# Softmax attention of 16 heads: maxima over two banks at once, maxima split before they are turned, two heads to an output slot, weighing in two pieces

### Which function is being tuned?

```python
def causal(x, W_dq, W_uq, W_dkv, W_uk, W_uv, W_o):        # the first of the two, 16 heads of 8
    Q, K, V = (heads of x @ W_dq @ W_uq), (x @ W_dkv @ W_uk), (x @ W_dkv @ W_uv)
    scores = jnp.einsum('bqhd,bkhd->bhqk', Q, K) / math.sqrt(D_K)
    causal = jnp.tril(jnp.ones((Sx, Sx), dtype=bool))
    scores = jnp.where(causal, scores, -jnp.inf)
    attn = jax.nn.softmax(scores, axis=-1)
    out = jnp.einsum('bhqk,bkhd->bqhd', attn, V).reshape(Bx, Sx, N_HEADS * D_K)
    return out @ W_o

def _mha(x, wi, bi, wo, bo):                              # the second, no mask
    q, k, v = (heads(t) for t in jnp.split(x @ wi.T + bi, 3, axis=-1))
    scores = jnp.einsum('bhqd,bhkd->bhqk', q, k) / jnp.sqrt(jnp.asarray(hd, x.dtype))
    attn = jax.nn.softmax(scores, axis=-1)
    o = jnp.einsum('bhqk,bhkd->bhqd', attn, v)
    o = o.transpose(0, 2, 1, 3).reshape(B, S, D)
    return o @ wo.T + bo
```

### Which lines change?

- The scores for the maxima go into two pairs of banks instead of two single banks. One VectorE reduction takes a pair (1024 elements a partition) and writes the negated maxima. Without the mask a pair is two heads. With the mask a half of the heads is three pairs: two with the masked diagonal blocks of four heads each, one with the unmasked far blocks of eight heads; a last small operation joins the far and near maxima. The columns that TensorE computes per head stay the same.
- GpSimd splits the maxima into three bf16 parts while the queries are still on the partitions; TensorE turns all 48 columns at once in bf16 and ScalarE copies them out in one operation.
- GpSimd lays the values out in slots of 32 columns, of which one head of a pair uses 0 to 8 and the other 16 to 24, so that two heads share a slot of the output bank; eight heads are weighed into the bank before it is copied, turned and divided.
- The weighing of four heads is issued in two pieces, one per 128 keys, one head step apart.
- The keys-on-partition scores have two banks instead of three, and with the mask their 384 columns lie side by side, so that one exponential takes them.
- The transposes of sums, maxima and outputs and the projection share one bank.

```diff
+            SW = SEQ + P if causal else TPB * SEQ
+            UNITS = s["mx"].per
...
+            def head(h):
+                g, j = h // HG, h % HG
+                return 8 * (g // 2) + 2 * j + g % 2
...
-                mx = sb(f"{tag}_mx", [P, NH, TPB], stack=st)
-                nm = sb(f"{tag}_nm", [P, TPB, NH], stack=st)
-                mpart = sb(f"{tag}_mpart", [NH, 3, SEQ], BF16, stack=st)
-                mrest = sb(f"{tag}_mrest", [NH, SEQ], stack=st)
-                pt = [sb(f"{tag}_pt{n}", [P, HG, TPB, SEQ], stack=st) for n in range(2)]
-                sums = [sb(f"{tag}_sums{n}", [P, SEQ], stack=st) for n in range(2)]
-                rec = sb(f"{tag}_rec", [P, TPB, HG], stack=st)
+                vp = [sb(f"{tag}_vp{n}", [P, TPB, NH, 32], stack=st) for n in range(2)]
+                nm = [sb(f"{tag}_nm{n}", [P, NH, TPB], stack=st) for n in range(2)]
+                mpart = sb(f"{tag}_mpart", [P, TPB, 3, NH], BF16, stack=st)
+                mrest = sb(f"{tag}_mrest", [P, TPB, NH], stack=st)
+                mT = sb(f"{tag}_mT", [3 * NH, SEQ], BF16, stack=st)
+                pt = [sb(f"{tag}_pt{n}", [P, HG, SW], stack=st) for n in range(2)]
+                sums = [sb(f"{tag}_sums{n}", [P, SEQ], stack=st) for n in range(BLOCKS)]
+                rec = sb(f"{tag}_rec", [P, TPB, 8], stack=st)
                 on = sb(f"{tag}_on", [P, TPB, NH, HD], stack=st)
                 oT = sb(f"{tag}_oT", [P, SEQ], stack=st)
+                identb = sb(f"{tag}_identb", [P, P], BF16, stack=st)
+                zero = sb(f"{tag}_zero", [P, 1], stack=st)
                 if causal:
+                    far = [sb(f"{tag}_far{n}", [P, NH], stack=st) for n in range(2)]
                     msk = sb(f"{tag}_msk", [P, 3 * P], stack=st)
                     mskb = sb(f"{tag}_mskb", [P, 3 * P], BF16, stack=st)
-                ps_1 = bank(f"{tag}_ps_1", st, 2)
-                ps_2 = bank(f"{tag}_ps_2", st, 3)
-                ps_o = bank(f"{tag}_ps_o", st)
-                ps_s = bank(f"{tag}_ps_s", st)
-                ps_m = bank(f"{tag}_ps_m", st)
+                ps_1 = bank(f"{tag}_ps_1", st, 4)
+                ps_2 = bank(f"{tag}_ps_2", st, 2)
+                ps_of = bank(f"{tag}_ps_o", st)
+                ps_mf = bank(f"{tag}_ps_m", st)
+                ps_o, ps_m = ps_of[:, 0, 0:SEQ], ps_mf[:, 0, 0:SEQ]
...
-                                sp.wait_ge(*at("mlo", b + 1, 1))
+                                sp.wait_ge(*at("mc", b + 1, 1))
                                 sp.wait_ge(*at("min", b + 1, 0))
-                                sp.dma_start(m_parts.rearrange("a h t -> h a t"), mpart[:, :, :]).then_inc(s["mout"].sem, 16)
+                                sp.dma_start(m_parts.rearrange("a h t -> (a h) t"), mT[:, :]).then_inc(s["mout"].sem, 16)
                                 sp.wait_ge(*at("mout", b + 1, 16))
                                 sp.dma_start(sq[ahead(u, r, 1)[0]][KR:KM, :, :], m_parts).then_inc(s["min"].sem, 16)
...
-                        def maximum(b, h):
-                            dve.wait_ge(*at("s1", b, h + 1))
-                            if h == 0:
-                                dve.wait_ge(*at("nm", b, 0))
-                            sv = ps_1[:, h % 2, :].rearrange("p (q k) -> p q k", q=TPB)
-                            if causal:
-                                dve.tensor_reduce(mx[:, h, 0:1], sv[:, 0, 0:P], AX, ALU.max)
-                                dve.tensor_reduce(mx[:, h, 1:2], sv[:, 1, :], AX, ALU.max).then_inc(s["mx"].sem, 1)
+                        def maximum(b, u, k):
+                            n = u % 2
+                            dve.wait_ge(*at("s1", b, k + 1))
+                            if k == 0:
+                                dve.wait_ge(*at("ml", b, -1))
+                            pair = ps_1[:, 2 * (k % 2):2 * (k % 2) + 2, :]
+                            if not causal:
+                                to, got = nm[n][:, 2 * k:2 * k + 2, :], pair.rearrange("p o (q c) -> p o q c", q=TPB)
+                            elif k % 3 < 2:
+                                h0 = 8 * (k // 3) + HG * (k % 3)
+                                to = nm[n][:, h0:h0 + HG, :].rearrange("p h q -> p q h")
+                                got = pair.rearrange("p o (h c) -> p o h c", h=HG)
                             else:
-                                dve.tensor_reduce(mx[:, h, :], sv, AX, ALU.max).then_inc(s["mx"].sem, 1)
-                        def norm(b, g):
-                            tv = ps_s[:, 0, 0:SEQ].rearrange("p (q j e) -> p q j e", q=TPB, j=HG)
-                            dve.wait_ge(*at("tu", b, g + 1))
-                            dve.wait_ge(*at("on", b, g))
+                                to = far[n][:, 8 * (k // 3):8 * (k // 3) + 8].rearrange("p (o h) -> p o h", o=2)
+                                got = pair.rearrange("p o (h c) -> p o h c", h=HG)
+                            dve.tensor_reduce(to, got, AX, ALU.max, negate=True).then_inc(s["mx"].sem, 1)
+                        def norm(b, k):
+                            tv = ps_m.rearrange("p (q h e) -> p q h e", q=TPB, e=16)
+                            dve.wait_ge(*at("tu", b, k + 1))
+                            dve.wait_ge(*at("on", b, k))
                             dve.reciprocal(rec[:, :, :], tv[:, :, :, HD]).then_inc(s["rec"].sem, 1)
-                            dve.wait_ge(*at("rec", b, g + 1))
-                            if g == 0:
+                            dve.wait_ge(*at("rec", b, k + 1))
+                            if k == 0:
                                 dve.wait_ge(*at("ot", b, 0))
-                            dve.tensor_tensor(on[:, :, HG * g:HG * (g + 1), :], tv[:, :, :, 0:HD],
-                                              rec[:, :, :].unsqueeze(3).to_broadcast([P, TPB, HG, HD]), ALU.mult
+                            dve.tensor_tensor(on[:, :, 8 * k:8 * (k + 1), :], tv[:, :, :, 0:HD],
+                                              rec[:, :, :].unsqueeze(3).to_broadcast([P, TPB, 8, HD]), ALU.mult
                                               ).then_inc(s["on"].sem, 1)
 
+                        def added(b):
+                            dve.wait_ge(*at("out", b, 1))
+                            xd = dst[:, ds(b * TPB, TPB), :]
+                            dve.tensor_tensor(xd, xd, ps_m.rearrange("p (t d) -> p t d", t=TPB), ALU.add
+                                              ).then_inc(s["x"].sem, 1)
                         def step(b, u, r, first, turn, body, tail):
-                            for g in range(GROUPS):
-                                for j in range(HG):
-                                    if j == 2 and g == 1 and turn:
-                                        dve.wait_ge(*at("mhi", b + 1, 1))
-                                        dve.wait_ge(*at("mlo", b + 1, 0))
-                                        dve.tensor_tensor(mrest[:, :], ps_m[0:NH, 0, 0:SEQ], mpart[:, 0, :], ALU.subtract
-                                                          ).then_inc(s["mr"].sem, 1)
-                                    if j == 2 and g == 3 and tail:
-                                        dve.wait_ge(*at("out", b - 1, 1))
-                                        xd = dst[:, ds((b - 1) * TPB, TPB), :]
-                                        dve.tensor_tensor(xd, xd, ps_m[:, 0, 0:SEQ].rearrange("p (t d) -> p t d", t=TPB),
-                                                          ALU.add).then_inc(s["x"].sem, 1)
-                                    if j == 3 and g < 2 and tail:
-                                        norm(b - 1, g + 2)
-                                    if j == 3 and g >= 2 and body:
-                                        norm(b, g - 2)
-                                    if first:
-                                        maximum(b + 2, HG * g + j)
+                            for k in range(UNITS):
+                                if first:
+                                    maximum(b + 2, u, k)
+                                if k == 0 and tail:
+                                    norm(b - 1, 0)
+                                if k == (2 if causal else 3) and tail:
+                                    norm(b - 1, 1)
+                                if k == UNITS - 2 and tail:
+                                    added(b - 1)
+                            if first and causal:
+                                dve.wait_ge(*at("mx", b + 2, UNITS))
+                                dve.tensor_tensor(nm[u % 2][:, :, 1], nm[u % 2][:, :, 1], far[u % 2][:, :], ALU.min
+                                                  ).then_inc(s["mf"].sem, 1)
                             if tail:
                                 count(dve, dst, (b - 1) * TPB, TPB, *at("x", b - 1, 1))
-                            if first:
-                                dve.wait_ge(*at("mx", b + 2, NH))
-                                dve.wait_ge(*at("mt", b + 2, 0))
```

(274 more changed lines are left out.)

1 line of the change is left out of this document (removed).

### What did one profiled run look like?

How to read it: one execution, slowest core, us unless ns; L and a number is a source line. 1 busy time by engine, 2 the same in 40 slices (tenths; PEclk the granted TensorE clock), 3 DMA queues, 4 the chain that set the end, 5 groups by cost and what they waited for, 6 DMA issues and landing times. The chain is left out here.

```text
span 3626.0 us, 80162 instructions
## 1 busy us (share of the span) xinstructions
PE 2650.3 (73%) x21921; PEld 1960.3 (54%) x21921; DVE 2408.2 (66%) x6445; ACT 1682.6 (46%) x4302; POOL 533.6 (15%) x545
## 2 busy tenths in 40 slices
PE   3556759999898578993559899966555999985180
PEld 1333454459787467992337777766332555544160
DVE  5824965248786435776667777746877888867267
ACT  2403613334364335662427666742242777762153
POOL 0000100000000375551000000000210000001663
PEclk7878959999997789996979999968896999995595
DMA  3096100100171012222955455300094555521123
GB/s 93 16 261 159 50 0 18 35 18 0 30 124 53 32 53 61 70 70 107 325 63 70 61 69 68 50 1 1 0 330 57 68 67 67 67 35 35 53 84 102
DMA packets 336083, 264.92 MB, mean 73 GB/s; under 512 B 23144, under 2 KB 317464, under 8 KB 335320
## 3 DMA queue, kind: packets, MB, share of 16 engines
q1 hardware_dynamic: 314224, 227.12, 30.6%
q0 software_dynamic: 12928, 26.70, 2.1%
q10 hardware_dynamic: 8704, 8.39, 0.8%
HBM read 145.70 MB, written 114.86 MB: 72 GB/s over the span
## 5 line engine op out<-in xcount | busy, mean ns | idle before, releaser
L2223 PE MATMUL h_ps<-h_sk,h_sq 128*128 128x256 bf16 (+1 forms) x2048 | 408.0, 268 | 122.4 <-DMA h_vb<-v_ones 101.0
L2238 PE MATMUL h_ps<-h_sq,h_sk 128*128 128x256 bf16 (+1 forms) x2048 | 394.4, 262 | 34.2 <-issue 16.5
L2155 DVE TENSOR_REDUCE h_mx<-h_ps 128x2 f32<-128x512 f32 x512 | 334.1, 685 | 83.1 <-PE h_ps L2223 65.2
L2327 ACT ACTIVATE h_pt<-h_ps 128x512 f32<-128x512 f32 x512 | 286.9, 593 | 65.9 <-PE h_ps L2238 54.9
L2223 PEld LDWEIGHTS h_ps<-h_sk,h_sq 128*128 128x128 bf16 x2048 | 174.6, 99 | 261.3 <-issue 126.7
L2324 ACT ACTIVATE h_pt<-h_ps 128x256 f32<-128x256 f32 x512 | 196.6, 384 | 114.7 <-PE h_ps L2241 112.8
L1604 POOL DMA_INDIRECT sorted_rows<-e_row,e_pos x192 | 184.9, 963 | 404.3 <-DVE e_row L1577 240.5
L2253 PE MATMUL h_ps_o<-h_pt,h_vb 128*9 128x256 f32 (+1 forms) x4096 | 243.0, 355 | 0.9 <-ACT h_pt L2327 0.5
L2238 PEld LDWEIGHTS h_ps<-h_sq,h_sk 128*128 128x128 bf16 x2048 | 198.8, 99 | 78.9 <-issue 21.1
L1764 POOL DMA_INDIRECT results<-e_y,e_ykey x208 | 211.8, 1019 | 182.5 <-DVE e_y L1753 177.7
L2152 DVE TENSOR_REDUCE h_mx<-h_ps 128x1 f32<-128x128 f32 x512 | 147.7, 289 | 131.5 <-PE h_ps L2226 128.5
(11 more groups left out here) (423 smaller groups left out, 6190.6 us busy)
## 6 DMA issues: line engine op xcount, KB each, us to landing
h_sq<-q_stack SPq DMA_DIRECT2D x64, 384.0 KB
h_sk<-k_stack SPq DMA_DIRECT2D x64, 384.0 KB
sorted_rows<-pad SPq DMA_DIRECT2D x26, 520.0 KB, 10.4
e_xt<-sorted_rows SPq DMA_DIRECT2D x104, 130.0 KB
e_got<-results SPq DMA_DIRECT2D x24, 512.0 KB, 6.5
q_stack<-p_parts SPq DMA_DIRECT2D x32, 384.0 KB, 3.1
k_stack<-p_parts SPq DMA_DIRECT2D x32, 384.0 KB, 3.7
v_ones<-p_v SPq DMA_DIRECT2D x32, 288.0 KB, 2.7
```

Of the source, the lines that this page charges most:

```text
L2155: dve.tensor_reduce(mx[:, h, :], sv, AX, ALU.max).then_inc(s["mx"].sem, 1)
L2223: ins = pe.matmul(o, sq[u][:, h, q * P:(q + 1) * P], sk[u][:, h, 0:nk], start=True, stop=not causal)
L2238: ins = pe.matmul(o[:, q0:], sk[u][:, h, t * P:(t + 1) * P], sq[u][:, h, q0:], start=True, stop=not causal)
L2327: act.activation(to, sv, ACT.Exp, scale=scale).then_inc(s["ex"].sem, 1)
```

### How long did it take before?

| | |
|---|---|
| median of 3 runs | 3623.22 us (3622.74 to 3632.6) |
| the profiled execution | 3627.79 us, span 3626.0 us |
| mean granted TensorE clock | 0.862 of full speed |
| busy over the span | TensorE 2650.3 us (73%), VectorE 2408.2 (66%), ScalarE 1682.6 (46%), GpSimd 533.6 (15%) |
| maxima of the causal attention | first at 1850.5 us, last at 2350.0 us |
| maxima of the full attention | first at 2755.2 us, last at 3228.4 us |

### Faster or slower?

Run time stayed within half a per cent, up by 0.27%.

The changed kernel takes 3636.5 us (median of 35 runs) where the kernel before takes 3625.8 us (36 runs); the ratio is 1.0027, with a 95% interval of 1.0021 to 1.0034. It is slightly slower, where 3.3% faster was forecast. The profiled execution spans 3632.5 us, against 3626.0 us before.

What follows compares the result with a forecast made beforehand. TensorE's in-order queue bounds both stages: floors 12.1 and 12.9 us plus waits 1.6 and 0.9 give 13.7 (full) and 13.8 us (causal), saving 128 us over 32 entries, less about 10: 3505 us, between 3465 and 3565.

Steps and rivals of the forecast that it cites:

- TensorE's floor: Both attention stages: TensorE's own work after the change, 12.1 us per entry in the full stage, 12.9 in the causal.
- new waits: Both stages: ScalarE's copies stall TensorE with two score banks; allowed 1.6 us (full) and 0.9 us (causal) above the floors.
- turns and projection: TensorE, both stages: turning and projecting add about 1.3 us per entry, estimated.
- The weighing is the mis-sized term: Full stage: a weighing keeps the next matmul away 0.98 us, four make 3.9 us; causal three quarters, 3.0 us.
- The relief of VectorE and ScalarE: Maxima 9.8 for 11.0 us (full), 7.3 for 11.3 us (causal); normalisations 1.3 us less; ScalarE loses copies and causal exponentials.
- The rival with two score banks as the cost: TensorE waits for ScalarE every head, 1.05 us each, 16.8 us per entry, with one turn bank: 3690 us; slower 0.05.

### Why was the prediction wrong?

**Forecast 3505 us, measured 3636.5 us: a speed-up was forecast and a small slow-down came.** The main cause: the change weighs four heads in two pieces instead of one, so an entry (one of the 32 sequences) has eight bursts of weighing matmuls for four. Each burst costs TensorE about 0.2 us beside its columns, and TensorE was the engine that set the pace (in 240 us of the changed kernel's full stage VectorE waited for it 41 us and ScalarE 73 us). With the pieces alone put into the old kernel it was 29 us slower (ratio 1.0080, 1.0053 to 1.0107). With the pieces alone taken out of the changed kernel it took 3617.2 us, 19 us less than the changed one and 0.26% less than the old one. The second cause is a new wait in the bank that all turns share: with the maxima turned one head step later the changed kernel was 16 us faster, in part because pauses of TensorE got shorter too. With both mended it took 3597.4 us, 0.72% under the old kernel.

**The step that failed is TensorE's floor.** The prediction put TensorE's own work after the change at 12.1 us an entry in the full stage and 12.9 us in the causal one, took the rest of the old time for waiting (3.0 and 3.5 us), and allowed 1.6 and 0.9 us of new waits. The table shows what an entry is made of, in us. For each kind of work it counts the distance from one start to the next when nothing holds it up; what the starts lose beyond that is the last line but one, waits and pauses together. A stage is taken as 31 entries from its first to its last weighing, so the parts are rounded; "forecast" is for the changed kernel.

| | full: before | forecast | after | causal: before | forecast | after |
|---|---|---|---|---|---|---|
| scores, both kinds | 6.9 | 6.9 | 6.9 | 8.7 | 8.6 | 8.7 |
| weighing, with entry and exit | 4.4 | 3.9 | 5.5 | 3.6 | 3.0 | 4.6 |
| turns and projection | 1.9 | 1.3 | 1.3 | 1.8 | 1.3 | 1.3 |
| waits and pauses | 1.9 | 1.6 | 1.0 | 1.9 | 0.9 | 2.1 |
| sum | 15.2 | 13.7 | 14.75 | 15.95 | 13.8 | 16.75 |

- *The weighing is the mis-sized term.* The forecast read 0.98 us from a burst's start to the next instruction, left out the 0.09 us ahead of it, and gave the same sum to a weighing in two pieces, as if half a burst cost half. A half takes 0.57 us and not 0.49, and the 0.09 us are paid twice. The term was 1.6 us an entry short in either stage: over 32 entries of both about 100 us, of the 131 us by which the forecast missed.
- *There was less waiting to win, and in the causal stage it did not go.* The old kernel's waits were about 1.9 us an entry, not 3.0 and 3.5. In the causal stage they rose to 2.1 us where 0.9 was allowed, some 40 us over 32 entries; in the full stage they fell to 1.0 us, under the 1.6 allowed. In the old kernel's causal stage not quite half of them came from pauses at the end of each turn of TensorE's loop, whose body is four entries: the six entries that hold a pause take 17.5 to 21.3 us where most others take 14.9 to 15.6, some 26 us together. The change was not aimed at them, and they grew: idle time with nothing to wait for went from 16.5 to 24.4 us. The 16.4 us that the forecast took for a causal entry came from a window of 240 us that holds four of these six pauses; from first to last weighing it is 15.95 us.
- *The relief of VectorE and ScalarE was right in size and worth little.* A maximum over 1024 elements took 1.224 us, forecast 1.22. VectorE was 79 us less busy in the causal stage and that stage became 25 us longer: it had not been what the stage waited for. In the full stage, where TensorE had waited for maxima, exponentials and the output copy, the change took 0.9 us of waits and 0.6 us of turns off an entry, and paid 1.0 us for the weighing: 13 us gained.
- *The rival with two score banks as the cost was wrong, as far as tested.* The old kernel with two banks took the same time (0.9994, 0.9982 to 1.0007). The pieces were not useless, though. With one piece in the changed kernel, TensorE's waits and pauses rose from 1.0 to 1.6 us an entry in the full stage and from 2.1 to 2.8 us in the causal one. Therefore taking the pieces out gave back only 19 of the roughly 60 us that the weighing itself got shorter. With both mended they are still 1.7 and 2.3 us, and the old kernel was beaten by about 26 us and not by the 120 us forecast.
- *What stays open.* The fixed cost of a burst is not that of the number format: f32 turns between bf16 scores take 0.22 us a pair like the scores, and a weighing costs the same whether an f32 turn or a bf16 score follows. Strips that start 32 partitions apart are what sets the weighing apart, but no run has the weighing without them, and the changed kernel's turn of the maxima (bf16, 48 partitions, no strips) has the 0.09 us ahead of it as well. Nor was it tried to shorten the loop's body, to see what the causal stage is without its pauses.

### What carries over to other kernels?

Before splitting a burst of matmuls that differs in kind from its neighbours, measure start to start what one costs with its entry and exit, at two lengths: the part that does not scale is paid for every piece. Take an engine's floor from the start-to-start distances of a whole stage, by kind of work, and call only the remainder waiting; an engine that is 95% busy has little to give when its neighbours get faster. When several uses are put into one shared bank, each use can be held by the reader of the one before; here moving one use by a head step was worth 16 us. A window of a stage that pauses at every turn of its loop should hold whole turns, or the entries counted in it come out too long or too short.

### What did the runs show of the hardware that was not expected?

- TensorE paused at fixed places of the causal loop with nothing to wait for: 16.5 us in all before, 24.4 us after, 43.7 us with the weighing in one piece, longest 3.9 us. In the kernel before it is one pause of 2.6 to 3.0 us at each of the six returns of the loop. The full stage, with two thirds of the matmuls per entry, shows none. Of the 103 packets of 16 KB of one of the two instruction queues, 66 fall into the causal stage and 9 into the full one (67 and 9 after). A loop body that is fetched anew on every turn fits this; it is inferred from where the packets lie, not tested.
- Around most of these pauses the granted clock falls to half for 3 to 7 us: in the kernel before at four of the six, 17 us of the causal stage in all (20 us in the changed kernel, 41 us with one piece). A pause of 3.0 us went by without a fall, and pauses of 2.4 and 2.5 us had one. Windows of the run with one piece, where a pause of 3.9 us ends at 1952.3 us:

```profile
1944.00:1951.00 7.00, 4.35 (x66) 3.62 (x63) 3.56 (x7) 2.92 (x7) 0.78 (x4) 1.00 0.27 37
1951.00:1957.00 6.00, 4.75 (x42) 3.85 (x46) 1.24 (x2) 1.47 (x3) 0.19 (x1) 0.52 0.01 3
1958.00:1984.00 26.00, 23.23 (x361) 19.18 (x359) 14.50 (x20) 15.06 (x35) 2.44 (x8) 1.00 0.62 78
```

The clock goes from 2.4 GHz to 1.2 GHz (1.00 to 0.52 in the rows) and back, and TensorE starts 42 matmuls in the 4.7 us after the pause where it starts 361 in 26 us at the full clock. A pause thus costs more than its length: in the kernel before the six pauses last 16.5 us and the entries that hold them are some 26 us longer.
- The output on 32 columns cost TensorE 0.02 us a burst more than on 9 (medians 1.003 and 0.984 us for 16 matmuls, 0.572 and 0.552 us for 8), as much as one weight load got longer (108 and 91 ns). With eight bursts an entry that is about 10 us over both stages, by this estimate as much as the whole measured slow-down. No run changed the columns alone.
